# Cross-attention and gathered experts on one core: gathers earlier, twelve matrix loads paced, three steps reordered

## The chip, the cores and the metric

One NeuronCore of a Trainium2 chip runs the whole program in one launch. The metric is the device time of that launch in microseconds, lower being better; a kernel's time is the median of its runs.

## The reference, cut to what matters

```python
# x, ctx: 32 x 128 tokens of 256 channels; 8 experts, hidden width 512
x = x + attention(layernorm(x), ctx)         # per token: softmax over its own 16 heads
h = layernorm(x)
gates = softmax(h @ w_red @ normed(wg).T)    # 8 scores per token
idx, score = argmax(gates), max(gates)
o = gelu(h @ W1[idx] + b1[idx]) @ W2[idx] + b2[idx]
out = x + o * score
```

The attention is within a token: 16 heads of 16 channels attend to one another. Each of the 4096 tokens then goes through one expert.

## The kernel before, in words

**Two stages.** The first works through 32 tiles of 128 tokens (the loop over `t` in `pool_attention`, `vector_attention`, `scalar_attention`, `tensor_attention`; one tile is in several phases at a time). It writes each tile's result, with what the second stage needs of it, as 128 rows of `row_scr` in DRAM. The second stage is the expert network: the tokens are sorted by expert into 34 slots of 128 rows, slots 0 to 12 from the first 20 tiles (their order is worked out while the other tiles are still in the first stage), slots 13 to 33 from the rest. Five slots (20, 23, 26, 29, 32) are mixed: four quarters of 32 rows, each of an expert of its own. A slot of one expert takes W1 and W2 from matrices that already lie in SBUF (`w1b`, `w2`). A mixed slot takes its first quarter from them too, and for the other three `sync_quarters` loads three matrices W1 into `first` and three W2 into `second`, 512 KB each, after the routing is known; the buffers are those of the first stage, two sets that alternate.

**The steps.** All engines run through the same steps `s`, each with its own code; the first eight steps (0 to 7) lie in the last turns of the first stage's loop (`t` = 34 to 41), the others behind it. In step `s`:

- POOL (`pool_ffn`) issues the gather of a slot's rows into `gr` (`pool_gather`, six buffers; a gather into a buffer used before waits for `yo`, the output of the slot that used it) and the scatter of slot `s - 4` to `out`, which waits for that slot's `yo`. From step 15 to 19 it also gathers the biases of the mixed slots (`pool_bias`). `pool_score` raises e to the scaled score of one of the last five tiles ("power"); the tile's row store on SP (`sync_row`) waits for it.
- ACT normalizes the gathered rows of slot `s - 1` (`scalar_rows`, L1105) and applies Gelu to slot `s - 2` (`scalar_ffn`, L1135). In steps 7 to 12 it also copies W1 or the turned rows for DVE.
- PE does the up product of slot `s - 2` (`tensor_up`, L1376), transposes the rows of slot `s - 1` (`tensor_rows`, L1388) and does the down product of slot `s - 3` (`tensor_down`, L1424; it counts the semaphore `down`). In steps 11 and 12 it also multiplies one-hot matrices made by DVE (`tensor_inverse`, L1330), which gives the order of slots 13 on.
- DVE copies W1 of slot `s - 1` out of `w1b` (`vector_weights`, L941), copies the turned rows to SBUF (`vector_turned`, L952) and makes the output of slot `s - 3` (`vector_down`, L984). The second routing is cut into parts (`vector_late`) that stand between them in steps 6 to 13; `vector_early` has those of the first.

**The order** on each engine is the order of the code, and semaphores tie the engines together. A waiting instruction holds everything behind it on its engine. SP issues its DMAs in the order of its code: the first stage's, the row stores, and then `sync_quarters(j)` for the five mixed slots `j`. For `j` = 0 it waits for `texp` (the experts of the slots, the last part of the routing); for `j` > 1 the three loads of W1 wait until the up product of mixed slot `j - 2` has run, and those of W2 until its down product. For `j` = 0 and 1 nothing further is waited for:

```python
if j > 1:
    eng.wait_ge(S["up"], MIX_SLOTS[j - 2] + 1)
```

Of the kernel before, what the change touches and what calls it, by code (L numbers as in the profile page):

```python
# [17 lines left out]
QUARTERS = P // QUARTER  # L18
# [23 lines left out]
S1 = (R1 * P - NE * (P - 1)) // P + 1  # L42
# [11 lines left out]
FIRST = NT + 2  # L54
HOLD = NT - CR
ROUTE = R1 + 7
SLOTS_AT = {t: (t - FIRST,) for t in range(FIRST, LAST + 1)}
NEXT = LAST + 1 - FIRST
# [3 lines left out]
STEADY = FIRST + 2  # L62
# [2 lines left out]
BIAS_AT = NEXT + 7  # L65
INVERSE_IN = (NEXT + 3, NEXT + 4)
ROWS_FIRST = 2
TAKEN_AT = 3
MOMENTS_HELD = FIRST
DOUBLE = 3  # L70
TAKEN_BY_SCALAR = (6, 7, 8, 9, 10, 11)
SCORES_AT = NEXT - 4
EULER = 2.718281828459045
TURNED_BY_SCALAR = (7, 8, 9, 10)
LATE_UP = {NEXT - 1: (1,), NEXT: (3,), NEXT + 1: (5,), NEXT + 2: (7,), NEXT + 3: (9,), NEXT + 4: (11,)}
# [19 lines left out]
def live(t):  # L95
    return 0 <= t < NT


def slotted(s):
    return 0 <= s < NS  # L100
# [18 lines left out]
def build(nc, x, xc, wkvT, wqT, wdT, Wd, bkvq, bd, bd_col, w_redT, wgT_in, wg, W1b, W2, b2, b12, out):  # L119
# [7 lines left out]
    with es:  # L127
# [3 lines left out]
        S = {n: es.enter_context(nc.semaphore(n)) for n in SEMS}  # L131
# [238 lines left out]
        def sync_quarters(eng, j):  # L370

            if j == 0:
                eng.wait_ge(S["texp"], 1)
                eng.wait_ge(S["idg"], 1)
                eng.wait_ge(S["x2"], NT)
                eng.wait_ge(S["pvo"], NT)
                for k in range(2):
                    eng.wait_ge(S[f"st_q{k}"], NH2 // 2 * 16)
            if j > 1:
                eng.wait_ge(S["up"], MIX_SLOTS[j - 2] + 1)  # L380
            e = [eng.value_load(texp[0:1, u:u + 1], min_val=0, max_val=NE - 1) for u in units(MIX_SLOTS[j])[1:]]
            for h, e_h in enumerate(e):
                eng.dma_start(first[j % 2][h], W1b.rearrange("e p n -> (e p) n")[bass.ds(e_h * P, P), 0:KC * HID]
                              ).then_inc(S[f"first{j % 2}"], 16)
            if j > 1:
                eng.wait_ge(S["down"], MIX_SLOTS[j - 2] + 1)
            for h, e_h in enumerate(e):
                eng.dma_start(second[j % 2][h], W2.rearrange("e p n -> (e p) n")[bass.ds(e_h * P, P), :]
                              ).then_inc(S[f"second{j % 2}"], 16)

# [74 lines left out]
        def pool_attention(eng, bound):  # L465
            for t in range(-1, LAST + 1):
# [15 lines left out]
                if live(d):  # L482
                    eng.wait_ge(S["rs"], t + 2)
                    eng.tensor_scalar(cat[d % CR][:, NB_:NB_ + 1], cat[d % CR][:, EXT - 1:EXT],
                                      cat[d % CR][:, RS:RS + 1], C ** 0.5, ALU.mult, ALU.mult).then_inc(S["nb"], 1)
                if t - FIRST >= SCORES_AT:
                    pool_score(eng, HOLD + t - FIRST - SCORES_AT)
                if t == 0:
                    pool_constants(eng)
                if live(z) and t < FIRST:  # L490
# [24 lines left out]

        def pool_ffn(eng, s, bound):
            c = s - 4
            gathers = (s,) if s < DOUBLE else (s, s + 1) if s == DOUBLE else (s + 1,)
            if s + 1 != S1:
                for a in gathers:  # L520
                    pool_gather(eng, a)
            if slotted(c):
                k = c % YR
                to = (idg if c < S1 else ids)[:, column(c):column(c) + 1]
                eng.wait_ge(S["yo"], c + 1)
                eng.indirect_dma_start(out, bass.IndirectOffsetOnAxis(ap=to, axis=0),  # L526
                                       yo[k], None, bounds_check=bound,
                                       oob_is_err=False).then_inc(S[f"sca{k}"], 16)
            if s + 1 == S1:
                pool_gather(eng, S1)  # L530
            if live(HOLD + s - SCORES_AT) and s >= NEXT:
                pool_score(eng, HOLD + s - SCORES_AT)
            if 0 <= s - BIAS_AT < MIX:
                pool_bias(eng, s - BIAS_AT)

        def pool_score(eng, d):
            if d == HOLD:
                eng.wait_ge(S["filled"], 3)
            eng.wait_ge(S["scaled"], d - HOLD + 1)
            eng.tensor_tensor(cat[d % CR][:, C:C + NE], euler[:, :], gsc[:, d - HOLD, :], ALU.pow  # L540
                              ).then_inc(S["powed"], 1)
# [142 lines left out]
        def vector_attention(eng):  # L684
            for t in range(LAST + 1):
                a, s0, s1, w = t, t - 6, t - 7, t - 8
# [56 lines left out]
                for s in SLOTS_AT.get(t, ()):  # L743
                    if t > NT + 8:
                        vector_slot(eng, s)
                        continue
                    if s == 1:
                        vector_early(eng, 8)
                        expand(eng, s1 + 1)
                    vector_weights(eng, s)  # L750
                    if s == TAKEN_AT:
                        vector_early(eng, 9)
                    if live(s1 + 1) and t + 1 > STEADY:
                        expand(eng, s1 + 1)
                    vector_turned(eng, s)
                    vector_down(eng, s)
# [237 lines left out]
        def scalar_attention(eng):  # L994
# [11 lines left out]
            for t in range(LAST + 1):  # L1006
# [2 lines left out]
                    scalar_pad(eng, z)  # L1009
                if live(s1) and t in TURNED_FIRST:  # L1010
                    scalar_expand(eng, s1)
                if t == FIRST + 3:
                    scalar_rows(eng, 3)
                if live(s0):
                    eng.wait_ge(S["lsub"], s0 + 1)
                    if s0 > 0:
# [10 lines left out]
                        scalar_ffn(eng, s)  # L1027
                for s in SLOTS_AT.get(t, ()):
                    if s >= ROWS_FIRST:
                        if s != 3:  # L1030
                            scalar_rows(eng, s)
                        scalar_weights(eng, s)
                if t == MOMENTS_HELD + 1:
                    scalar_gate(eng, t - 1)
# [497 lines left out]
```

## Time and profile before

| | us |
|---|---|
| median of 3 runs | 348.45 |
| lowest and highest | 347.44, 352.26 |
| the profiled execution, in all | 347.23 |
| its span | 345.3 |

The span reaches from the first to the last instruction or transfer of the profiled execution. All times of rows are microseconds from its start. In a row of a timeline stand the start, the busy time, the engine, the line, the operation, what it writes and reads, how many instructions are merged, and in brackets the idle time before it with what ended it.

### The profile page before, as it was taken

Reading aid. Unit: us, or ns where it says so; the run is one execution under the profiler, and the core shown is the slowest. Engines: PE = TensorE matmul, PEld = TensorE weight load, DVE = VectorE, ACT = ScalarE, POOL = GpSimd, SP = SyncE. Lnnn points to the kernel's source line nnn. Section 1 sums busy time; section 2 is a strip of 40 time slices with the busy share of each in tenths; the row PEclk is TensorE's granted clock in tenths of the full one; section 3 lists DMA queues with packets and bytes.
Section 4 is the critical chain, followed back from the end, with each engine's and each line's share of the span. In section 5 each row is a group of like instructions: output and inputs, shape, how many; then the busy total and the mean of one; then the engine's idle time right before and its main releaser. Section 6 shows DMA issues by size and latency. Waiting matters only on the chain. (4 is left out here: it accounts for less than half of the span.)

```text
span 345.3 us, 10881 instructions
## 1 busy us (share of the span) xinstructions
PE 319.8 (93%) x3799; PEld 261.7 (76%) x3799; DVE 246.0 (71%) x703; ACT 183.4 (53%) x483; POOL 250.5 (73%) x386
## 2 busy tenths in 40 slices
PE   6899899999999999999789799989967899999995
PEld 5687678888888888777667588879857778768673
DVE  6645699888888888899989667885635455655652
ACT  1001567887788778868875755673313343334321
POOL 3577789999899999878888788883764665554323
PEclk9989999999999999999999999999998999999999
DMA  6799988999999999999999212421399827898500
GB/s 222 239 265 269 274 237 232 276 270 258 257 263 298 305 314 303 311 298 281 303 325 405 63 49 72 102 80 48 104 373 405 317 75 257 296 361 293 212 26 30
DMA packets 59364, 80.86 MB, mean 234 GB/s; under 512 B 36766, under 2 KB 46127, under 8 KB 59312
## 3 DMA queue, kind: packets, MB, share of 16 engines
q1 hardware_dynamic: 54864, 68.50, 65.3%
q0 software_dynamic: 3664, 10.81, 9.4%
q10 hardware_dynamic: 784, 0.87, 0.7%
q8 instruction: 31, 0.51, 0.6%
q14 instruction: 21, 0.17, 0.1%
HBM read 59.01 MB, written 21.41 MB: 233 GB/s over the span
## 5 line engine op out<-in xcount | busy, mean ns | idle before, releaser
L462 POOL TENSOR_TENSOR x<-ql,mask 128x1024 f32<-128x1024 f32 x32 | 60.6, 1893 | 2.7 <-DVE r L814 0.5
L1424 PE MATMUL bQ<-w,wA 128*128 x224 | 53.5, 382 | 1.5 <-DVE r L984 1.0
L1071 ACT ACTIVATE pad<-ql 64x512 f32<-64x512 f32 x64 | 40.0, 624 | 22.5 <-DMA ql<-qkv_scr 22.1
L526 POOL DMA_INDIRECT out<-r,ids x21 | 23.0, 1094 | 37.8 <-DVE r L984 37.1
L565 POOL DMA_INDIRECT r<-row_scr,idg x34 | 36.4, 1072 | 13.6 <-issue 13.2
L1424 PEld LDWEIGHTS bQ<-w,wA 128*128 128x128 f32 x224 | 40.5, 190 | 7.3 <-issue 3.0
L1094 ACT ACTIVATE ax<-bA,mask 128x256 f32<-128x256 f32 x91 | 36.3, 473 | 2.4 <-PE bA L1283 2.1
L1376 PE MATMUL bL<-wA,r 128*128 128x128 f32 x240 | 31.2, 286 | 5.7 <-issue 3.7
L1376 PEld LDWEIGHTS bL<-wA,r 128*128 128x128 f32 x240 | 30.0, 200 | 7.7 <-issue 5.3
L1271 PE MATMUL bQ<-wA,r 128*128 128x265 f32 x128 | 34.6, 393 | 0.3 <-DVE wA L601 0.3
L1229 PE MATMUL bY<-wD,oT 128*128 128x265 f32 x128 | 34.7, 393 | 0.0
L1175 PE MATMUL bKV<-wA,cp 128*128 128x256 f32 x128 | 34.0, 389 | 0.4 <-POOL cp L447 0.4
L952 DVE COPY wA<-bT 128x256 f32<-128x256 f32 x30 | 12.7, 424 | 30.2 <-PE bT L1388 16.7
L1172 PE MATMUL bKV<-wA,r 128*128 128x256 f32 x128 | 33.2, 381 | 0.4 <-DMA wA<-in_wkvT 0.4
L481 POOL TENSOR_TENSOR cat<-ve,half 128x2 f32<-128x2 f32 x42 | 30.3, 721 | 3.5
L1135 ACT ACTIVATE wA<-bL,r 128x128 f32<-128x128 f32 x60 | 17.1, 370 | 25.6 <-PE bL L1376 20.5
L1376 PE MATMUL bKV<-wA,r 128*128 128x128 f32 x224 | 27.9, 277 | 2.4 <-issue 1.6
L1376 PEld LDWEIGHTS bKV<-wA,r 128*128 128x128 f32 x224 | 26.5, 192 | 4.4 <-issue 2.9
L1018 ACT ACTIVATE bX<-bL 128x256 f32<-128x256 f32 x32 | 11.8, 370 | 33.5 <-DVE bL L705 32.6
L984 DVE SCALAR_TENSOR_TENSOR r<-bQ,rsc,r 128x256 f32<-128x256 f32 x33 | 16.0, 485 | 17.4 <-PE bQ L1424 8.1
L1135 ACT ACTIVATE wA<-bKV,r 128x128 f32<-128x128 f32 x56 | 15.9, 367 | 23.2 <-issue 8.5
L1175 PEld LDWEIGHTS bKV<-wA,cp 128*128 128x128 f32 x128 | 24.5, 193 | 4.8 <-POOL cp L447 1.4
(226 smaller groups left out, 724.0 us busy)
## 6 DMA issues: line engine op xcount, KB each, us to landing
qkv_scr<-qkv SPq DMA_DIRECT2D x16, 768.0 KB, 4.8
ql<-qkv_scr SPq DMA_DIRECT2D x32, 384.0 KB, 6.1
r<-in_xc SPq DMA_DIRECT2D x15, 512.0 KB, 5.9
xt<-in_W1b SPq DMA_DIRECT2D x9, 512.0 KB
row_scr<-cat SPq DMA_DIRECT2D x32, 133.5 KB
w1b<-in_W1b SPq DMA_DIRECT2D x8, 514.0 KB, 7.1
w<-in_W SPq DMA_DIRECT2D x8, 512.0 KB
xt<-in_x SPq DMA_DIRECT2D x15, 256.0 KB, 6.1
```

Of the source, the lines that this page charges most:

```text
L462: eng.tensor_tensor(quarter(kx[:, z % 2, :]), spread(ql[z // 2 % 2][:, :, z % 2, 0:HD]), mask_k, ALU.mult).then_inc(S["kx"], 1)
L481: eng.tensor_tensor(cat[d % CR][:, RS:RX + 1], ve[:, :], half2[:, :], ALU.pow).then_inc(S["rs"], 1)
L565: eng.indirect_dma_start(gr[k], None, row_scr[0:R1 * P] if a < S1 else row_scr, bass.IndirectOffsetOnAxis(ap=idg[:, column(a):column(a) + ...
L1071: i_ = eng.activation(pad[n, z % 3, :].rearrange("p (k g h d) -> p k g h d", k=2, g=NG_, h=2) [:, :, :, h, :], ql[z // 2 % 2][n, :, z % 2, ...
L1094: i_ = eng.activation(quarter(ax[:, :])[:, :, b, :], bA[:, 0:C].rearrange("p (g i) -> p g i", g=NG_), ACT.Copy, scale=mask4[:, b:b + 1])
L1135: i_ = eng.activation(hT[a % 2][:, k, :], bH[a % 2][:, k * P:(k + 1) * P], ACT.Gelu, bias=w1s[a % 2][:, KC * HID + k:KC * HID + k + 1])
L1172: eng.matmul(bKV[:, 0:C], xcT[:, a % XC, KC + k, :], wT[:, k, 0:C], start=(k == 0), stop=(k == KC - 1))
L1175: i_ = eng.matmul(bKV[:, C:2 * C], cp[a % 2][:, k, :], wT[:, k, C:2 * C], start=(k == 0), stop=(k == KC - 1))
L1229: i_ = eng.matmul(bY[:, 0:EXT], oT[:, k, :], wD[:, k, :], start=(k == 0), stop=(k == KC - 1))
L1271: i_ = eng.matmul(bQ[:, 0:EXT], xcT[:, a % XC, k, :], wT[:, k, 2 * C:3 * C + NL], start=(k == 0), stop=(k == KC - 1))
L1376: i_ = eng.matmul(bH[a % 2][:, k * P:(k + 1) * P], w1s[a % 2][:, c * HID + k * P:c * HID + (k + 1) * P], gT[a % 2][:, c, :], start=(c == 0 ...
L1424: i_ = eng.matmul(down_bank(b)[:, 0:C], hT[b % 2][:, k, :], w2[:, bass.ds(eb * (KH * C) + k * C, C)], start=(k == 0), stop=(k == KH - 1))
```

## The change

The constants of the kernel have `S1` = 13, `NEXT` = 8, `FIRST` = 34, `STEADY` = 36, `HOLD` = 27. Five things are changed.

- **Loads.** Each of the first twelve matrix loads (`j` = 0 and 1) waits on `down`. The thresholds are 11, 11, 12, 12, 13, 13, 14, 14, 15, 15, 16, 16; a threshold of 11 is reached when the down product of slot 10 has run.
- **Gathers.** From step 4 on, the gather in step `s` is that of slot `s + 2`, where it was `s + 1`; slot 5 is gathered just ahead of step 4. Slots 13 and 14 are both gathered in step 12, behind its scatter.
- **Powers.** The first power comes in step 5, where it was 4, and all five stand in `pool_ffn` behind the gather and the scatter of their step, where four stood ahead of them.
- **Rows of slot 2.** `scalar_rows` of step 3 stood at the head of turn 37 on ACT, ahead of the last Exp of the first stage. It now stands behind that Exp and the Gelu of slot 0.
- **Expand.** In step 2, DVE's expansion of the attention weights stands ahead of the copy of W1, where it stood behind it.

```diff
--- before.py
+++ after.py
@@ -65,11 +65,13 @@
 BIAS_AT = NEXT + 7
 INVERSE_IN = (NEXT + 3, NEXT + 4)
 ROWS_FIRST = 2
+EXPANDED_FIRST = (1, 2)
+PACED_FROM = S1 - 2
 TAKEN_AT = 3
 MOMENTS_HELD = FIRST
 DOUBLE = 3
 TAKEN_BY_SCALAR = (6, 7, 8, 9, 10, 11)
-SCORES_AT = NEXT - 4
+SCORES_AT = NEXT - 3
 EULER = 2.718281828459045
 TURNED_BY_SCALAR = (7, 8, 9, 10)
 LATE_UP = {NEXT - 1: (1,), NEXT: (3,), NEXT + 1: (5,), NEXT + 2: (7,), NEXT + 3: (9,), NEXT + 4: (11,)}
@@ -380,11 +382,15 @@
                 eng.wait_ge(S["up"], MIX_SLOTS[j - 2] + 1)
             e = [eng.value_load(texp[0:1, u:u + 1], min_val=0, max_val=NE - 1) for u in units(MIX_SLOTS[j])[1:]]
             for h, e_h in enumerate(e):
+                if j < 2:
+                    eng.wait_ge(S["down"], PACED_FROM + ((QUARTERS - 1) * 2 * j + h) // 2)
                 eng.dma_start(first[j % 2][h], W1b.rearrange("e p n -> (e p) n")[bass.ds(e_h * P, P), 0:KC * HID]
                               ).then_inc(S[f"first{j % 2}"], 16)
             if j > 1:
                 eng.wait_ge(S["down"], MIX_SLOTS[j - 2] + 1)
             for h, e_h in enumerate(e):
+                if j < 2:
+                    eng.wait_ge(S["down"], PACED_FROM + ((QUARTERS - 1) * (2 * j + 1) + h) // 2)
                 eng.dma_start(second[j % 2][h], W2.rearrange("e p n -> (e p) n")[bass.ds(e_h * P, P), :]
                               ).then_inc(S[f"second{j % 2}"], 16)
 
@@ -483,8 +489,8 @@
                     eng.wait_ge(S["rs"], t + 2)
                     eng.tensor_scalar(cat[d % CR][:, NB_:NB_ + 1], cat[d % CR][:, EXT - 1:EXT],
                                       cat[d % CR][:, RS:RS + 1], C ** 0.5, ALU.mult, ALU.mult).then_inc(S["nb"], 1)
-                if t - FIRST >= SCORES_AT:
-                    pool_score(eng, HOLD + t - FIRST - SCORES_AT)
+                if t == FIRST + DOUBLE + 1:
+                    pool_gather(eng, DOUBLE + 2)
                 if t == 0:
                     pool_constants(eng)
                 if live(z) and t < FIRST:
@@ -515,8 +521,8 @@
 
         def pool_ffn(eng, s, bound):
             c = s - 4
-            gathers = (s,) if s < DOUBLE else (s, s + 1) if s == DOUBLE else (s + 1,)
-            if s + 1 != S1:
+            gathers = (s,) if s < DOUBLE else (s, s + 1) if s == DOUBLE else (s + 2,)
+            if s + 2 not in (S1, S1 + 1):
                 for a in gathers:
                     pool_gather(eng, a)
             if slotted(c):
@@ -528,7 +534,8 @@
                                        oob_is_err=False).then_inc(S[f"sca{k}"], 16)
             if s + 1 == S1:
                 pool_gather(eng, S1)
-            if live(HOLD + s - SCORES_AT) and s >= NEXT:
+                pool_gather(eng, S1 + 1)
+            if s >= SCORES_AT and live(HOLD + s - SCORES_AT):
                 pool_score(eng, HOLD + s - SCORES_AT)
             if 0 <= s - BIAS_AT < MIX:
                 pool_bias(eng, s - BIAS_AT)
@@ -746,11 +753,12 @@
                         continue
                     if s == 1:
                         vector_early(eng, 8)
+                    if s in EXPANDED_FIRST:
                         expand(eng, s1 + 1)
                     vector_weights(eng, s)
                     if s == TAKEN_AT:
                         vector_early(eng, 9)
-                    if live(s1 + 1) and t + 1 > STEADY:
+                    if live(s1 + 1) and t + 1 >= STEADY and s not in EXPANDED_FIRST:
                         expand(eng, s1 + 1)
                     vector_turned(eng, s)
                     vector_down(eng, s)
@@ -1009,8 +1017,6 @@
                     scalar_pad(eng, z)
                 if live(s1) and t in TURNED_FIRST:
                     scalar_expand(eng, s1)
-                if t == FIRST + 3:
-                    scalar_rows(eng, 3)
                 if live(s0):
                     eng.wait_ge(S["lsub"], s0 + 1)
                     if s0 > 0:
@@ -1027,8 +1033,7 @@
                         scalar_ffn(eng, s)
                 for s in SLOTS_AT.get(t, ()):
                     if s >= ROWS_FIRST:
-                        if s != 3:
-                            scalar_rows(eng, s)
+                        scalar_rows(eng, s)
                         scalar_weights(eng, s)
                 if t == MOMENTS_HELD + 1:
                     scalar_gate(eng, t - 1)
```

## Rows read from the trace of the kernel before

**Rows 1.** The page, its 40 slices of the span: PE and the DMA engines.

```profile
PE   6899899999999999999789799989967899999995
...
DMA  6799988999999999999999212421399827898500
```

**Rows 2.** Busy us by stretch: sum, PE, PEld, DVE, ACT, POOL, clock, DMA, GB/s.

```profile
250.00:260.00 10.00, 6.28 (x40) 5.29 (x38) 3.22 (x8) 1.63 (x5) 6.23 (x6) 1.00 1.00 369
260.00:270.00 10.00, 9.09 (x53) 8.71 (x54) 5.60 (x16) 4.88 (x15) 5.32 (x5) 0.83 1.03 414
270.00:280.00 10.00, 8.72 (x63) 7.99 (x62) 5.14 (x13) 3.26 (x10) 6.29 (x7) 1.00 0.56 197
...
300.00:310.00 10.00, 10.00 (x93) 6.90 (x92) 5.08 (x14) 3.86 (x12) 5.63 (x6) 1.00 0.97 338
```

**Rows 3.** Timeline of PE: the up products (L1376) of slots 13 to 18.

```profile
248.32 2.02 PE L1376 MATMUL bL<-wA,r 128*128 128x128 f32 x16
...
253.35 1.95 PE L1376 MATMUL bKV<-wA,r 128*128 128x128 f32 x16
...
260.91 3.53 PE L1376 MATMUL bL<-wA,r 128*128 128x128 f32 x16 [3.66 <-issue]
...
266.22 1.95 PE L1376 MATMUL bKV<-wA,r 128*128 128x128 f32 x16
...
269.95 1.95 PE L1376 MATMUL bL<-wA,r 128*128 128x128 f32 x16
...
275.13 2.02 PE L1376 MATMUL bKV<-wA,r 128*128 128x128 f32 x16 [1.28 <-issue]
```

**Rows 4.** Timeline of DVE and ACT in the same stretch.

```profile
250.90 0.48 DVE L984 SCALAR_TENSOR_TENSOR r<-bQ,rsc,r 128x256 f32<-128x256 f32 x1 [1.79 <-remote]
...
260.34 1.14 ACT L1135 ACTIVATE wA<-bKV,r 128x128 f32<-128x128 f32 x4 [7.75 <-remote]
...
260.38 0.42 DVE L952 COPY wA<-bT 128x256 f32<-128x256 f32 x1 [5.64 <-remote]
```

**Rows 5.** Timeline of SP: issues of matrix loads.

```profile
248.50 2.20 SPq L383 DMA_DIRECT2D xt<-in_W1b  x3
...
255.94 1.48 SPq L383 DMA_DIRECT2D x<-in_W1b  x3
...
286.67 1.28 SPq L383 DMA_DIRECT2D xt<-in_W1b  x3
```

**Rows 6.** Waits from 212.9 to 232 us; columns: us in total, times, longest.

```profile
ACT r L1105 <- DMA r<-row_scr,idg: 3.1, 2, 1.8
...
DVE r L984 <- PE bQ L1424: 1.4, 1, 1.4
```

**Rows 7.** Timeline of PE from 225 to 232 us.

```profile
225.23 2.02 PE L1376 MATMUL bKV<-wA,r 128*128 128x128 f32 x16 [0.80 <-ACT wA L1135]
...
231.84 0.84 PE L1330 MATMUL bO<-x 128*128 128x44 bf16 x8 [0.64 <-DVE x L896]
```

**Rows 8.** Timeline from 190 to 196 us.

```profile
190.59 0.43 DVE L705 TENSOR_TENSOR bL<-bL,mx 128x256 f32<-128x256 f32 x1
...
191.95 0.60 ACT L1105 ACTIVATE r<-r 128x256 f32<-128x256 f32 x1 [1.42 <-DMA r<-row_scr,idg]
...
192.88 2.05 PE L1376 MATMUL bL<-wA,r 128*128 128x128 f32 x16 [1.97 <-ACT bX L1018]
...
194.13 1.14 ACT L1135 ACTIVATE wA<-bKV,r 128x128 f32<-128x128 f32 x4
...
195.52 1.99 PE L1424 MATMUL bQ<-w,wA 128*128 x8 [0.16 <-issue]
```

**Rows 9.** Waits over the whole span: POOL's scatters, columns as in rows 6.

```profile
POOL out L526 <- DVE r L984: 40.3, 21, 3.1
```

**Rows 10.** DMA queues from 257 to 260 us; columns: packets, MB, share of 16 engines.

```profile
q1 hardware_dynamic: 160, 0.59, 48.4%
q0 software_dynamic: 125, 0.52, 47.8%
```

## The prediction

> **What bounds the kernel now.** I read the slices of the page first: PE is at 9 tenths nearly everywhere, with a dent around slices 28 to 30, and there the DMA engines are full (digit 9) after six slices at 1 to 4 [rows 1]. The table by stretches sizes the dent: PE is busy 6.28, 9.09 and 8.72 us of three successive 10 us, while at 300 to 310 us it is busy 10.00 with the DMA engines no less full (0.97) [rows 2]. So a full DMA is not by itself what stops PE. Next the starts of the up products on PE [rows 3]. From 266.22 to 269.95 us a whole slot takes 3.73 us: PE works back to back, and that is its floor. The steps around it take 5.03 (248.32 to 253.35), 7.56 (to 260.91), 5.31 (to 266.22) and 5.18 (269.95 to 275.13), so they lose 1.30, 3.83, 1.58 and 1.45 us: 8.16 us together. The third loss is clock: after 3.66 us of idle PE its sixteen products take 3.53 instead of 1.95 us, and the granted clock of 260 to 270 us is 0.83 [rows 2, 3].
>
> What stops the slots: ACT's Gelu of slot 14 starts at 260.34 and DVE's copy of the turned rows of slot 15 at 260.38, both late by 5 us [rows 4], though PE had finished what they wait for by about 255.5 (the up at 253.35 plus 1.95, the two transposes right behind). The trace names no engine, only "remote", for 7.75 and 5.64 us. The same word stands at 250.90 on DVE for 1.79 us [rows 4]. SP's rows show what runs then: three matrix loads at 248.50 and three more at 255.94, each followed at once by its second half [rows 5]: twelve loads of 512 KB in 11 us. From 286.67 on SP sends three together and, by the code, the next three only after a down product: the stretch of 300 to 310 us above lies in that rhythm. No gather of the rows is late in this stretch; they are late earlier, at slots 7 and 8 (3.1 us in two waits of ACT), and there PE meets another bound behind them: it waits 0.64 us at 231.84 for DVE's one-hot matrix, and in all of 213 to 232 us DVE itself waited for PE only once, 1.4 us [rows 6, 7]. DVE with the routing work sets the end of that stretch.
>
> **The change part by part.** The sum is made against the profiled execution: 345.3 us span, 347.23 us in all; that is 1.22 below the median of 348.45. A difference of 2% (7.0 us) is about what a measurement can tell from no change.
>
> *Loads spread (SP).* No DMA is added. Each of the first twelve loads gets a wait on down. SP reaches them at 248.50, when PE starts the up of slot 13 and twelve downs are just counted: the thresholds 11, 11, 12, 12 let the first four go as now. Then two go after each down of slots 12, 13, 14 and 15, so from about 253.5 to 265 us, two per slot. Behind the waits on SP stands nothing but the next loads; the reads of the expert numbers for the second mixed slot are behind the first six loads as before. The first products that need them are those of slot 20, seven slots after its last load was let go, so no product gets late. Two loads per 3.73 us are 281 GB/s (1.05 MB), gather and scatter of a slot 72 (0.27 MB), the bias gather of these slots 105 (0.39 MB; sizes from the code): 458 GB/s, a little over the 414 that the engines moved at best [rows 2]. So the engines stay full to the end of the spreading, but the heap in the queue grows by some 0.7 MB (44 GB/s for 15 us) instead of by six loads. Later three loads and three more cost PE nothing. From both sides: if the heap is what holds DVE and ACT, the 3.83 and the 1.58 go; if it is not, 0 is gained. The first 1.30 belongs to the first loads, which don't change: I leave it, between 0 and 1.30 gained. The last 1.45 lies where bias gathers and the last loads overlap: I take half, 0.7, between 0 and 1.45. Value: 3.83 + 1.58 + 0.7 = 6.1 us; ends 0 and 8.16. What is late next is PE itself at 3.73 us a slot.
>
> *Rows of slot 2 behind the first Gelu (ACT).* Now ACT sits 1.42 us waiting for the gather and 0.60 on the rows, and only then does the last Exp; PE's up of slot 1 waits for that Exp with 1.97 us of idle [rows 8]. DVE's subtraction that Exp needs ended at 191.02, so Exp can start near 191.1 instead of at the end of the rows, 192.5: 1.4 earlier. The Gelu of slot 0 then ends at 195.27 - 1.4 = 193.9, the rows follow (0.60, to 194.5) and their transposes (0.4), and the down of slot 0 starts near 195.0 instead of 195.52: 0.5 us gained, because rows and transposes now stand between. PE has work from there on, so it stays a gain. Bounds: 0 (the gather lands later still, ACT then waits behind the Gelu) and 1.4.
>
> *Gathers.* The gather of step s is now of slot s + 2, and its buffer is that of the slot whose scatter comes next: it waits for the same output. So in the steady part it moves only from behind the scatter to before it, and the scatter leaves one gather later. POOL can bear it: its scatters waited 40.3 us for outputs, 21 times [rows 9], and the scatter's buffer is wanted four slots later. In the early part it is a real slot more, as slot 5 is gathered ahead of step 4. ACT's 3.1 us at slots 7 and 8 go; what PE lost behind them (0.80 us of idle before its up at 225.23) it would lose at 231.84 instead, since DVE has not become faster [rows 7]. Value 0; bounds 0.5 lost (a scatter that comes late once) and 0.8 gained.
>
> *Powers behind transfers.* The five powers on POOL go one step later and behind gather and scatter. Their readers are the row stores on SP, and the first gather of all tiles (slot 13) waits for the last of them; that gather is in step 12, the last power now in step 9, three slots or 11 us before. Value 0; if that cover were gone, one slot, 3.7 us.
>
> *DVE's expand before the weight copy in step 2.* Same work in another order, PE's values product gets its input sooner and the copy comes later. Both are done before the up of slot 1, where PE idled 1.97 us, of which the earlier Exp leaves 0.6 [rows 8]. Value 0, bounds 0.6 either way.
>
> Sum: 347.23 - 6.1 - 0.5 = 340.6. Timed runs stand a little above the profiled one (1.22 in the median); I add a third of it: **341.0 us**.
>
> *A rule against it.* In the stretch 257 to 260 us the hardware queue of the loads had 48.4% and POOL's software queue 47.8% of the DMA engines: the heap did not keep the others out [rows 10]. The Trainium skill ("DMA: Bandwidth & Descriptors", section on queues, rings and completion order) says that each DMA engine goes round the queues that have work, packet by packet. The trace agrees. By that rule a heap in one queue delays the others hardly more than two loads would.
>
> **Rivals.**
> A. *The heap is not the cause.* Mechanism in this kernel: the queues share evenly whatever stands in one, the engines are as full as before while the loads are spread (458 against 414 GB/s), and what holds DVE and ACT is the full engines together with the bias gathers. For it: the even shares [rows 10], and the 1.45 us late in the stretch. Against: 0.97 full at 300 to 310 without loss. It gives 347.2 - 0.5 = 346.7, measured about 347.3. (It is how the rule of the Trainium skill's "DMA: Bandwidth & Descriptors" above would have it.)
> B. *Slower: every batch costs.* The first three loads were followed by 1.30 us of loss. If each issue of loads holds DVE and ACT whatever its size, there are now five issue times (the first, and after slots 12 to 15) in place of two. At 1.79 us each, the wait seen at the first batch [rows 4], that is 8.95 us, and one fall of the clock 1.58: 10.5 against the 8.16 of now, less 0.5: 349.1. It decides from (8.16 + 0.5 - 1.58) / 5 = 1.4 us per issue. Against: the rhythm of three and three from 286.67 on, with PE at 10.00 of 10 us in it.
> C. *More goes.* All 8.16 us, the upper 0.8 of the gathers and 1.4 of the Gelu: 347.23 - 10.4 = 336.8, measured about 337.2.
>
> **How the numbers follow.** Forecast 0.50, with a range of its own of 339 to 344; A 0.22, C 0.18, B 0.07, and 0.03 for something unnamed. Range: from C at 336.5 up to A with some room, 348.0; B's middle is left out. Faster by over 2% means below 341.5: all of C, and 0.31 of the forecast's half, since 341.0 lies just under the line: 0.49. Within 2%: the rest of the forecast 0.19, A 0.22, most of B 0.06: 0.47. Slower: 0.04.
>
> **What would show it.** Right: SP's loads from 248 us on stand as four, then pairs some 3.7 us apart; the up products of slots 15 to 17 start 3.7 to 4 us apart; no "remote" wait over 2 us on DVE or ACT; the clock stays 1.00 between 250 and 270 us; ACT's Exp follows DVE's subtraction at once, and the down of slot 0 is half a microsecond earlier; no wait of ACT for gathers at slots 7 and 8, but a longer one of PE for the one-hot matrix. Wrong: the losses of slots 14 to 19 are there again at the pairs (A or B), or PE waits for matrices at slots 20 or 23.

## The result, and the profile after

The changed kernel takes 344.54 us (median of 22 runs, 341.43 to 348.00), the one before 346.64 us (22 runs, 343.22 to 352.26). The ratio is 0.9938, 95% interval 0.9916 to 0.9961: faster by 0.6%, some 2.1 us. Ratios, here and below, leave out the runs in a slower state that some executions of any kernel fall into, so they are not quite the quotients of the medians. The forecast was 341.0 us, with a range of its own of 339 to 344 that this misses; the wide range of 336.5 to 348.0 holds it. The profiled execution has a span of 342.0 us and takes 343.74 us in all.

The slices of the page after, PE and the DMA engines, beside [rows 1]:

```profile
PE   6999899999999999989878899989987989999995
...
DMA  6799889999999899998999412331299948899500
```

The dent is still there, only more even. The stretches, columns as in [rows 2]:

```profile
250.00:260.00 10.00, 8.62 (x55) 7.62 (x56) 5.38 (x14) 3.26 (x10) 6.95 (x7) 1.00 0.94 317
260.00:270.00 10.00, 8.44 (x58) 7.60 (x57) 5.18 (x16) 4.21 (x14) 7.01 (x7) 1.00 1.02 382
270.00:280.00 10.00, 8.79 (x63) 7.43 (x65) 4.84 (x13) 4.43 (x13) 6.23 (x7) 1.00 0.69 262
```

PE now does 8.62, 8.44 and 8.79 us of work where it did 6.28, 9.09 and 8.72, and the granted clock is 1.00 throughout, where it had fallen to 0.83. The up products of slots 13 to 19 on PE, against [rows 3]:

```profile
247.34 1.95 PE L1381 MATMUL bL<-wA,r 128*128 128x128 f32 x16
...
252.39 1.95 PE L1381 MATMUL bKV<-wA,r 128*128 128x128 f32 x16
...
256.99 2.02 PE L1381 MATMUL bL<-wA,r 128*128 128x128 f32 x16 [0.70 <-issue]
...
262.89 2.02 PE L1381 MATMUL bKV<-wA,r 128*128 128x128 f32 x16 [1.56 <-issue]
...
266.70 1.95 PE L1381 MATMUL bL<-wA,r 128*128 128x128 f32 x16
...
270.43 1.95 PE L1381 MATMUL bKV<-wA,r 128*128 128x128 f32 x16
...
275.53 2.02 PE L1381 MATMUL bL<-wA,r 128*128 128x128 f32 x16 [1.21 <-issue]
```

The steps take 5.05, 4.60, 5.90, 3.81, 3.73 and 5.10 us. Two are at or near the floor of 3.73; the other four still lose. What stops them bears the same name as before (timeline of DVE and ACT, against [rows 4]):

```profile
249.94 0.48 DVE L992 SCALAR_TENSOR_TENSOR r<-bQ,rsc,r 128x256 f32<-128x256 f32 x1 [2.10 <-remote]
...
256.42 1.14 ACT L1140 ACTIVATE wA<-bKV,r 128x128 f32<-128x128 f32 x4 [4.79 <-remote]
256.46 0.42 DVE L960 COPY wA<-bT 128x256 f32<-128x256 f32 x1 [2.69 <-remote]
...
262.32 1.14 ACT L1140 ACTIVATE wA<-bL,r 128x128 f32<-128x128 f32 x4 [4.28 <-remote]
262.37 0.42 DVE L960 COPY wA<-bT 128x256 f32<-128x256 f32 x1 [2.57 <-remote]
```

DVE and ACT are let go by "remote" within 0.05 us of each other, at 256.4 and at 262.3 (and once more at 275.0), and at 256.42 PE had long done its part: the up that ACT waits for ran from 252.39 to 254.34. The single stall of 7.75 us has become several of 2.1 to 4.8. Part of each is rightful waiting for the product; counted from the product's end, the signal to ACT came 5.04 us late at 260.34 before, and comes 2.08 us late at 256.42 and 3.31 us late at 262.32 now. In the trace's record of semaphores the update for the up of slot 14 itself stands at 260.31 in the kernel before, 5.01 us behind the product's end at 255.30; for slot 12, in an undisturbed step, it stands 0.01 us behind. So it is PE's signal that is late, and not ACT or DVE in acting on it. SP's rows, against [rows 5], show that the pacing itself works:

```profile
248.29 2.31 SPq L387 DMA_DIRECT2D xt<-in_W1b  x3
251.15 0.34 SPq L394 DMA_DIRECT2D x<-in_W  x1
252.72 0.85 SPq L394 DMA_DIRECT2D qkv<-in_W  x2
258.77 5.54 SPq L387 DMA_DIRECT2D x<-in_W1b  x3
264.49 2.88 SPq L394 DMA_DIRECT2D ql<-in_W  x2
267.55 0.33 SPq L394 DMA_DIRECT2D ax<-in_W  x1
```

Four loads, then two; the second slot's follow from 258.77 to 267.9, where twelve went out in 11 us before. So the loads are spread, and the losses are not gone.

The head of the second stage, against [rows 8]:

```profile
190.82 0.43 DVE L712 TENSOR_TENSOR bL<-bL,mx 128x256 f32<-128x256 f32 x1
...
191.29 0.37 ACT L1024 ACTIVATE bX<-bL 128x256 f32<-128x256 f32 x1 [0.99 <-DVE bL L712]
...
191.71 2.05 PE L1381 MATMUL bL<-wA,r 128*128 128x128 f32 x16 [0.60 <-ACT bX L1024]
...
192.97 1.14 ACT L1140 ACTIVATE wA<-bKV,r 128x128 f32<-128x128 f32 x4
...
193.99 0.61 ACT L1110 ACTIVATE r<-r 128x256 f32<-128x256 f32 x1
...
194.93 1.92 PE L1429 MATMUL bQ<-w,wA 128*128 x8
```

Exp (L1024) starts 0.04 us after DVE's subtraction is done, PE waits 0.60 us instead of 1.97 for it, the rows of slot 2 follow the Gelu, and the first down starts at 194.93 instead of 195.52. And the two places of [rows 7]:

```profile
223.43 1.95 PE L1381 MATMUL bKV<-wA,r 128*128 128x128 f32 x16
...
231.04 0.85 PE L1335 MATMUL bO<-x 128*128 128x44 bf16 x8 [1.71 <-DVE x L904]
```

ACT's waits for the gathers of slots 7 and 8 are gone, PE starts the up of slot 8 1.8 us earlier, and then waits 1.71 us (0.64 before) for DVE's one-hot matrix.

### The profile page after: what moved, and what is told of

It reads as the page before. It is cut to its first block and busy times, and to the rows that moved or that the text cites. A ratio compares the mean times of both kernels' runs of the same rounds, so it can differ in the third digit from the quotient of the medians.

```text
span 342.0 us, 10881 instructions
## 1 busy us (share of the span) xinstructions
PE 317.6 (93%) x3799; PEld 259.9 (76%) x3799; DVE 244.5 (71%) x703; ACT 183.3 (54%) x483; POOL 250.6 (73%) x386
## 5 line engine op out<-in xcount | busy, mean ns | idle before, releaser
L532 POOL DMA_INDIRECT out<-r,ids x21 | 21.5, 1025 | 19.0 <-DVE r L992 14.4
L1234 PE MATMUL bY<-wD,oT 128*128 128x265 f32 x128 | 35.4, 400 | 0.0
L1276 PE MATMUL bQ<-wA,r 128*128 128x265 f32 x128 | 33.9, 387 | 0.3 <-DVE wA L608 0.3
L1180 PE MATMUL bKV<-wA,cp 128*128 128x256 f32 x128 | 33.2, 381 | 1.0 <-POOL cp L453 1.0
L1381 PE MATMUL bL<-wA,r 128*128 128x128 f32 x240 | 29.7, 277 | 2.5 <-issue 1.9
L1381 PEld LDWEIGHTS bL<-wA,r 128*128 128x128 f32 x240 | 28.4, 192 | 4.6 <-issue 3.5
L1024 ACT ACTIVATE bX<-bL 128x256 f32<-128x256 f32 x32 | 11.9, 371 | 32.3 <-DVE bL L712 31.7
```

The lines of the kernel that those rows point to most:

```text
L1180: i_ = eng.matmul(bKV[:, C:2 * C], cp[a % 2][:, k, :], wT[:, k, C:2 * C], start=(k == 0), stop=(k == KC - 1))
L1234: i_ = eng.matmul(bY[:, 0:EXT], oT[:, k, :], wD[:, k, :], start=(k == 0), stop=(k == KC - 1))
L1276: i_ = eng.matmul(bQ[:, 0:EXT], xcT[:, a % XC, k, :], wT[:, k, 2 * C:3 * C + NL], start=(k == 0), stop=(k == KC - 1))
L1381: i_ = eng.matmul(bH[a % 2][:, k * P:(k + 1) * P], w1s[a % 2][:, c * HID + k * P:c * HID + (k + 1) * P], gT[a % 2][:, c, :], start=(c == 0 ...
```

## The experiments

The prediction's theory is that the heap of loads holds back ACT and DVE (theory 2 in the expectations of e1 and e2, whose theory 1 is PE's reads of expert numbers). Rivals: those reads; full DMA engines; the bias gathers. The table gives for each kernel the lengths of steps 13 to 18 on PE (from the start of one up product to the next) and the sum of what they lose against 3.73 us each. One profile stands behind each row, so a difference of 2 us between rows that both lose says little. In e1, e9 and e10 the first loss lies a step earlier (step 12 takes 5.03, 5.88 and 5.84 us, in the others 4.27 to 4.49), e10 goes on losing to step 29, and e1, e11 and e17 lose another 0.6 to 1.1 us in step 19.

| kernel | 13 | 14 | 15 | 16 | 17 | 18 | lost |
|---|---|---|---|---|---|---|---|
| before | 5.03 | 7.56 | 5.31 | 3.73 | 5.18 | 3.81 | 8.2 |
| after | 5.05 | 4.60 | 5.90 | 3.81 | 3.73 | 5.10 | 5.8 |
| e1_noread | 4.29 | 4.54 | 5.86 | 3.81 | 3.73 | 3.73 | 3.6 |
| e2_noload | 5.03 | 3.74 | 8.00 | 5.45 | 3.73 | 3.73 | 7.3 |
| e3_bias | 4.96 | 4.64 | 3.81 | 3.73 | 3.73 | 3.73 | 2.2 |
| e4_unpaced | 5.00 | 4.64 | 4.93 | 3.84 | 8.00 | 5.44 | 9.5 |
| e5_nobias | 5.06 | 3.73 | 3.74 | 3.73 | 3.73 | 3.73 | 1.3 |
| e6_nobias_unpaced | 5.04 | 3.73 | 3.73 | 3.73 | 3.73 | 3.74 | 1.3 |
| e7_own_rows | 4.80 | 3.92 | 5.58 | 4.58 | 7.28 | 5.46 | 9.2 |
| e8_gelu_only | 5.02 | 4.64 | 5.91 | 3.81 | 3.73 | 5.01 | 5.7 |
| e9_sp_bias | 3.81 | 3.73 | 3.73 | 3.73 | 3.74 | 3.73 | 0.1 |
| e10_thirds | 3.81 | 5.28 | 4.27 | 3.98 | 5.62 | 3.93 | 4.5 |
| e11_one_third | 5.00 | 4.75 | 4.92 | 3.96 | 5.63 | 3.89 | 5.8 |
| e12_direct | 4.96 | 3.73 | 3.73 | 3.74 | 3.73 | 3.73 | 1.2 |
| e13_row_gather | 5.04 | 3.87 | 7.96 | 5.43 | 3.73 | 3.74 | 7.4 |
| e14_before_sp | 5.06 | 4.60 | 3.80 | 3.74 | 3.73 | 3.73 | 2.3 |
| e15_sp_unpaced | 5.02 | 3.73 | 3.73 | 3.73 | 3.73 | 3.74 | 1.3 |
| e16_gathers | 4.99 | 4.60 | 4.90 | 3.88 | 8.00 | 5.47 | 9.5 |
| e17_every_second | 5.07 | 4.59 | 3.81 | 3.73 | 4.42 | 4.24 | 3.5 |
| e18_every_third | 4.99 | 4.63 | 3.80 | 3.73 | 5.18 | 3.81 | 3.8 |

### First four: neither the loads nor PE's reads

**e1_noread.**

```diff
+if S1 < b < MIX_SLOTS[0]:
+    held_t[b] = 0
-if slotted(b) and not mixed(b):
+elif slotted(b) and not mixed(b):
     held_t[b] = eng.value_load(...)
```

> The kernel after, but PE doesn't read the expert numbers of slots 14 to 19 (the down products of these six slots all use expert 0's W2, so their output is another). Theory 1: the late Gelus and copies are PE's signals that go out late, because PE's sequencer sits in its read of an expert number from SBUF while the DMA engines are full. Then the up products of slots 13 to 19 stand about 3.8 us apart, of the 5.8 us that these steps lose in the kernel after some 4 to 5 go, no wait on DVE or ACT ends by 'remote' with over 1 us, and the ratio to before is 0.980 to 0.985. Theory 2: the heap of loads or the full engines hold DVE and ACT themselves: nothing changes, ratio 0.992 to 0.996.

344.61 us, ratio 0.9926 (0.9897 to 0.9955). The stalls stay; PE's reads are not the cause.

**e2_noload.** In `sync_quarters`, for both halves of the matrices:

```diff
 if j < 2:
-    eng.wait_ge(S["down"], ...)
+    continue
```

> The kernel after without the twelve loads of the first two mixed slots (their quarters 1 to 3 use expert 0's matrices from SBUF, so slots 20 and 23 give another output). The DMA engines are then busy under half from 248 to 270 us. Theory 1 and theory 2 both expect the losses of slots 13 to 17 to go (5 us, ratio 0.980 to 0.984); a loss that stays at slots 18 and 19 belongs to the bias gathers. If the losses stay, neither holds and it is the code or the reads alone.

343.71 us, ratio 0.989 (0.9848 to 0.9932). With no matrix loads in the stretch at all (the DMA engines are 0.48 busy from 250 and 0.35 from 260 us on), a stall like that of [rows 4] is there (timeline of PE, POOL, ACT and DVE):

```profile
260.25 0.98 POOL L555 DMA_INDIRECT pad<-in_b,texp  x1 [0.31 <-issue]
260.99 1.14 ACT L1140 ACTIVATE wA<-bL,r 128x128 f32<-128x128 f32 x4 [6.19 <-remote]
...
262.40 0.42 DVE L960 COPY wA<-bT 128x256 f32<-128x256 f32 x1 [5.88 <-remote]
...
262.93 3.15 PE L1382 MATMUL bKV<-wA,r 128*128 128x128 f32 x16 [4.11 <-issue]
```

ACT and DVE stand 6.19 and 5.88 us, PE idles 4.11 us and its next up takes 3.15 instead of 1.95 us. The prediction's theory falls, and so does any that needs full engines: neither a heap nor loads that fill the engines are needed.

**e3_bias.**

```diff
-BIAS_AT = NEXT + 7
+BIAS_AT = NEXT + 12
```

> The kernel after with the five bias gathers five steps later (steps 20 to 24 in place of 15 to 19), out of the spread loads. If the sum of loads and bias gathers is what fills the DMA engines, the loss before the up of slot 19 (1.4 us) goes and some 1 to 2 us of the others: ratio 0.986 to 0.990, unless steps 20 to 24 lose it instead. If the loads alone do it: ratio as after, 0.992 to 0.996, with only the 1.4 us moved.

343.97 us, ratio 0.9933 (0.9893 to 0.9972). Steps 15 to 18 are at or near the floor although the paced loads still run there. The steps 19 to 23, where the gathers now stand, take 4.53, 4.45, 4.64, 5.34 and 6.42 us; in e5_nobias the same five take 20.31 us, 5.07 less. These losses follow the bias gathers. Step 14 still takes 4.64; more on it at e18.

**e4_unpaced.** The twelve waits on `down` are left out.

> The kernel after without the twelve waits on down: the other four edits alone. If the spreading is worth what the two traces show (2.5 of 3.3 us), the ratio is 0.997 to 1.000 and a wait of 4 to 5 us on DVE and ACT stands again near 260 us. If the spreading is worth nothing and the order edits are the gain, 0.992 to 0.995.

345.92 us, ratio 0.9942 (0.9905 to 0.9979), against 0.9938 with the pacing. Within the intervals, the gain that the change has is there without the paced loads.

### Without the bias gathers, and with other rows

**e5_nobias, e6_nobias_unpaced.** The mixed slots add other data; e6 also leaves out the twelve waits.

```diff
-eng.indirect_dma_start(bias[j], None, b12, ...).then_inc(S[f"bias{j}"], 16)
-eng.wait_ge(S[f"bias{j}"], 16)
-... bH[a % 2][:, :], bias[j][:, 0:HID],
+... bH[a % 2][:, :], w1f[:, 0:HID],
```

> The changed kernel without the five bias gathers (128 rows of 3 KB each). The mixed slots add the first 512 columns of w1b and the first 256 of b2b in place of their biases, so the output is another one; the loads stay paced. Theory 'the bias gathers hold the signals': the steps 14 to 18 run at 3.7 to 3.9 us each, only the 1.3 us of step 13 remain of the losses, and the time is 4 to 5 us below the changed kernel's (344.5 in its runs so far): 339.5 to 340.5. Theory 'full DMA engines, whoever fills them': the loads still run at two per slot, so at least half of the losses stays and the time is 342 to 344.

> As e5_nobias, but the twelve loads go in two bursts of six again (the twelve waits on down are left out). Theory 'the bias gathers hold the signals': as e5_nobias within 0.5 us, and no wait named remote over 2.1 us; then a heap of loads costs nothing. Theory 'the heap of loads holds the signals, and the bias gathers do it too': the stall of 5 to 8 us at the second burst (about 256 us) is there again, and the time is 4 us or more above e5_nobias.

337.39 us, ratio 0.9731 (0.9686 to 0.9776), and 338.83 us, ratio 0.9761 (0.9713 to 0.9809). Both have clean steps from 14 on, with and without the heap: it costs nothing there. The two profiles' spans differ by 1.3 us, and step 9, before any load, takes 6.97 us against 8.58. The gain was larger than expected: 7.1 us against the change's 344.54.

**e7_own_rows.** 128 copies of the table, and another row for each partition.

```diff
-"b12": np.concatenate((i["b1"], i["b2"]), 1),
+"b12": np.tile(np.concatenate((i["b1"], i["b2"]), 1), (P, 1)),
+after(eng.scalar_tensor_tensor(tsum[:, UNITS:], pid[:, :].broadcast_to((P, MIX)), float(NE),
+                               tsum[:, UNITS:], ALU.mult, ALU.add))
```

> The changed kernel with 128 copies of the table of biases (8 rows of 3 KB) in DRAM; the row number gets 8 times the partition added (one more DVE instruction of about 0.2 us in the last part of the routing), so that the 128 partitions of a bias gather read 128 different rows instead of at most four. The same bytes, the same number of rows, the same steps. Theory 'what holds the signals is the reading of the same few rows 128 times': the losses of steps 14 to 18 go as in e5_nobias, 339.5 to 341. Theory 'it is the bytes and packets of the bias gathers': the steps look as in the changed kernel (4.6, 5.9, 3.8, 3.7, 5.1) and the time is 344 to 345.

344.46 us, ratio 0.9915 (0.988 to 0.995), steps as bad as before. Reading the same few rows is not it.

**e8_gelu_only.**

```diff
-if t == FIRST + 3:
-    scalar_rows(eng, 3)
...
-if s != 3:
-    scalar_rows(eng, s)
+scalar_rows(eng, s)
```

> The kernel before with only one edit of the change: the rows of slot 2 on ACT behind the last Exp and the first Gelu. By the prediction this is worth 0.5 us (0 to 1.4), ratio 0.9985. If the whole gain of the change (2.1 us) is this edit: ratio 0.994. If it is the gathers, the powers or the expand: ratio 1.0.

345.76 us, ratio 0.9965 (0.9928 to 1.0002): 1.2 us faster, from 2.5 to nothing. Unpaced, it has nearly the steps of the changed kernel (5.7 lost, one profile each): that these losses are smaller than before needs no pacing.

### Queue, bytes, form

**e9_sp_bias.**

```diff
-eng.indirect_dma_start(bias[j], None, b12, ...)
+for h, e_h in enumerate(e):
+    eng.dma_start(bias[j][quarter_rows(h), :], b12[bass.ds(e_h, 1), :].broadcast_to((QUARTER, HID + C))
+                  ).then_inc(S[f"bias{j}"], 16)
```

> The changed kernel with the biases of the mixed slots brought by SP: it reads all four expert numbers of a slot and issues four DMAs of 32 rows of 3 KB in front of the slot's matrices (one row of the table, repeated over 32 partitions). The same bytes into the same buffers, 393 KB a slot, but in the hardware queue of the loads; POOL issues none. Theory 'it is the bytes that go to the bias buffers, or the full engines': losses of 4 us or more stay in steps 13 to 19, 343 to 345. Theory 'it is POOL's software queue that holds the signals while it works on the large bias gathers': the steps from 14 on run clean at 3.7 to 3.9 us, 337.5 to 339, as in e5_nobias (337.4), and both kernels are beaten by over 2%.

338.05 us (337.30 to 339.98) against 344.72 us of the kernel before on the same chip, ratio 0.982 (0.9767 to 0.9873): faster than both kernels, with nothing left out. The stretches, columns as in [rows 2]:

```profile
250.00:260.00 10.00, 10.00 (x69) 9.38 (x69) 6.22 (x18) 4.71 (x15) 6.11 (x6) 1.00 0.91 297
260.00:270.00 10.00, 10.00 (x70) 9.41 (x69) 6.05 (x17) 4.79 (x15) 6.55 (x6) 1.00 1.03 350
270.00:280.00 10.00, 10.00 (x73) 7.79 (x72) 5.59 (x15) 2.93 (x8) 5.12 (x6) 1.00 0.73 281
```

PE is busy in all of the 30 us, with the DMA engines as full as ever (0.91, 1.03, 0.73). The Trainium skill ("DMA: Bandwidth & Descriptors", section SWDGE vs HWDGE vs iDMA) has descriptors of POOL's DMAs written by software on POOL, and those of SP's made by hardware that never touches that path; no run here shows who writes them. What e9 shows is that the form on SP cost PE nothing; by e12 below plain DMAs from POOL cost next to nothing either, so that difference alone doesn't explain the stalls.

**e10_thirds.** Tables of 256 columns; a third of a bias in each of the steps 15 to 29.

```diff
-if 0 <= s - BIAS_AT < MIX:
-    pool_bias(eng, s - BIAS_AT)
+if 0 <= s - BIAS_AT < 3 * MIX:
+    pool_bias(eng, (s - BIAS_AT) // 3, (s - BIAS_AT) % 3)
```

> The changed kernel with each bias gather cut into three of 256 columns (128 rows of 1 KB, the size of a gather of rows), one in each of the steps 15 to 29: the same bytes in POOL's queue, at a third of the rate, 15 issues in place of 5. Theory 'a gather of 3 KB rows asks for more than the queue can bear, one of 1 KB rows does not': the losses of steps 14 to 18 go, each step loses under 0.3 us, 338 to 340. Theory 'every byte in POOL's queue costs': 7 us of loss, spread over steps 15 to 29, 344 to 346.

357.02 us, ratio 1.0335 (1.0276 to 1.0394): slower than either theory had it. Against e9, fifteen issues of a third cost (357.02 - 338.05) / 15 = 1.26 us each, and five of a third (e11, the same chip) (345.28 - 338.05) / 5 = 1.45. Five whole ones cost (344.54 - 338.05) / 5 = 1.30 by medians from different chips, and 0.8 by the ratios 0.9938 and 0.982. It is the issue that costs, not the byte; its price is known to between 0.8 and 1.5 us.

**e11_one_third.** Five gathers, of 256 columns only.

> The changed kernel with the five bias gathers at their steps, but of 256 of the 768 columns only: 128 rows of 1 KB each. The mixed slots add columns of w1b in place of the bias in front of Gelu and the gathered third behind the down product, so the output is another one. The number of issues is that of the change, the bytes a third. Theory 'the issue or the index costs': 7 us of loss as in the change, 344 to 345. Theory 'the bytes cost in proportion': 2.3 us of loss, 339.5 to 340. Theory 'a threshold in POOL's queue': no loss, 337.5 to 338.5.

345.28 us, ratio 1.0013 (0.9978 to 1.0049): a third of the bytes, no less loss.

**e12_direct.**

```diff
-eng.indirect_dma_start(bias[j], None, b12, bass.IndirectOffsetOnAxis(...))
+eng.dma_start(bias[j], b12[j:j + 1, :].broadcast_to((P, HID + C)))
```

> The changed kernel with the five bias gathers replaced by DMAs without an index in the same places of POOL's code: one fixed row of the table (row j for the j-th mixed slot) repeated over 128 partitions. The same bytes, buffers, issuing engine and steps; the experts are not the right ones, so the output is another one. Theory 'the indirect form (its list of indices) holds the signals': the steps are clean, 337 to 339. Theory 'the software queue with 393 KB per step holds them': steps 14 to 18 lose as in the change, 344 to 345.

339.86 us, ratio 0.9857 (0.9794 to 0.992), clean from step 14 on. The same bytes from POOL's queue without a list of indices do no harm. POOL's timeline:

```profile
253.15 1.01 POOL L532 DMA_INDIRECT out<-r,idg  x1 [0.30 <-issue]
254.15 0.71 POOL L555 DMA_DIRECT2D pad<-in_b  x1
255.17 1.02 POOL L571 DMA_INDIRECT r<-row_scr,idg  x1 [0.30 <-issue]
256.49 1.02 POOL L532 DMA_INDIRECT out<-r,idg  x1 [0.30 <-issue]
```

A plain DMA stands between the indirect ones without a gap; POOL is as busy as in the change (6.82 us of the ten from 250 and 7.67 of the ten from 260 us on, against 6.95 and 7.01). From 251.66 to 261.41 it has no pause over 0.31 us, and yet PE's steps 14 and 15 take 3.73 us each: a busy POOL alone doesn't hold the signals. Whether the plain form is harmless, or only breaks up the run of indirect ones, isn't shown.

**e13_row_gather.**

```diff
-eng.indirect_dma_start(bias[j], None, b12, bass.IndirectOffsetOnAxis(ap=texp[...], axis=0))
+eng.indirect_dma_start(bias[j][:, 0:ROW], None, row_scr, bass.IndirectOffsetOnAxis(ap=idg[...], axis=0))
```

> The changed kernel with each of the five bias gathers replaced, in its place of POOL's code, by one more gather of token rows (128 rows of 1 KB from row_scr, with a column of idg, as the gathers of rows have it). The mixed slots add columns of w1b and b2b in place of their biases, so the output is another one. Theory 'any third indirect DMA in a step holds PE's signals': steps 14 to 18 lose as in the change and as with a third of the bias (345.3): 343.5 to 345.5. Theory 'it is something of the bias gathers, their list of experts or their table': clean steps, 337 to 338.5 as with no bias gathers (337.4).

343.62 us, ratio 0.9933 (0.9899 to 0.9966). An ordinary gather of rows as third indirect DMA of a step does the same harm (timeline, then the stretch from 260 us, columns as in [rows 2]):

```profile
254.26 2.02 PE L1382 MATMUL bL<-wA,r 128*128 128x128 f32 x16
...
259.53 0.98 POOL L555 DMA_INDIRECT pad<-row_scr,idg  x1 [0.31 <-issue]
261.65 1.14 ACT L1141 ACTIVATE wA<-bL,r 128x128 f32<-128x128 f32 x4 [6.33 <-remote]
261.69 0.42 DVE L961 COPY wA<-bT 128x256 f32<-128x256 f32 x1 [4.61 <-remote]
...
262.22 3.65 PE L1382 MATMUL bKV<-wA,r 128*128 128x128 f32 x16 [3.60 <-issue]
```

```profile
260.00:270.00 10.00, 7.78 (x46) 7.58 (x47) 4.59 (x13) 3.62 (x12) 4.81 (x5) 0.83 0.76 263
```

The up that starts at 254.26 is over at 256.28; ACT hears of it at 261.65. PE idles 3.60 us, its next up takes 3.65 us, and the granted clock of that stretch is 0.83, as in [rows 2].

### What the parts are worth

**e14_before_sp, e15_sp_unpaced.** The edit of e9 on the kernel before; e9 without the twelve waits.

> The kernel before with the biases brought by SP as in e9_sp_bias (four plain DMAs of 32 rows a slot), nothing of the change. Theory 'the indirect bias gathers were the 8.2 us of steps 13 to 19, and the change is worth what its order edits bring': 338 to 341, about 2 us above e9_sp_bias (338.0). Theory 'the loads in two heaps cost something of their own': 342 or more, with steps of 5 us or more at the second heap.

> e9_sp_bias without the twelve waits on down, so the change's order edits and the biases through SP with the loads in two heaps. Theory 'pacing is worth nothing': 338.0 within 0.6 us. Theory 'pacing is worth something once the bias gathers are gone' (e6_nobias_unpaced was 1.4 us above e5_nobias, most of it in step 9, before any load): 339.2 or more, with the extra time in steps 13 to 19.

339.44 us, ratio 0.9797 (0.9748 to 0.9845), and 338.41 us, ratio 0.9758 (0.9699 to 0.9817), on one chip. Plain biases are worth about 2% on the kernel before; the order edits add 1.0 us by the medians, which the intervals don't tell from nothing. Pacing (338.05 in e9, on another chip) can't be told from nothing: in the ratios e15 is the better of the two.

**e16_gathers.** Gathers and powers alone; the rest as before.

> The kernel before with two edits of the change alone: the gathers three slots ahead and the powers behind them; loads, rows of slot 2 and expand as before. By the prediction 0 (0.8 gained to 0.5 lost), ratio 0.998 to 1.0015. If the gathers carry most of the 2.1 us of the change: 0.994 to 0.996.

346.37 us, ratio 1.0045 (1.0007 to 1.0084): no gain, perhaps a loss of 0.2 to 2.9 us.

**e17_every_second, e18_every_third.** All five gathers, spread out (n = 2 and 3).

```diff
-if 0 <= s - BIAS_AT < MIX:
-    pool_bias(eng, s - BIAS_AT)
+if 0 <= s - BIAS_AT < n * MIX and (s - BIAS_AT) % n == 0:
+    pool_bias(eng, (s - BIAS_AT) // n)
```

> The changed kernel with the five indirect bias gathers in every second step (15, 17, 19, 21, 23 in place of 15 to 19), otherwise the same: the same issues, bytes and lists. In the runs so far the held signals came 0.9 to 1.4 us after the end of a run of mostly six or more indirect DMAs that POOL issued one behind the other (gaps of 0.30 us). Theory 'only such unbroken runs hold the signals': with two indirect DMAs in every second step POOL gets pauses, runs are of five at most, and nearly all of the loss goes: 338 to 341. Theory 'each third indirect DMA costs 1.3 us wherever it stands' (e10_thirds: 15 of them, 19 us above e9_sp_bias): 344 to 345.

> As e17_every_second, but in every third step (15, 18, 21, 24, 27; the biases are used in steps 22, 25, 28, 31, 34). Theory 'only unbroken runs hold the signals': 337.5 to 339, as with the biases through SP, and steps 13 to 19 at 3.7 to 3.9 us. Theory 'each third indirect DMA costs 1.3 us': 344 to 345.

344.01 us, ratio 0.9877 (0.9837 to 0.9917), and 345.14 us, ratio 0.9964 (0.993 to 0.9998). The theory that long unbroken runs do it falls in that form. In e18 the steps with a loss are 14, 17, 20, 23 and 26, each 0.9 to 1.7 us above its like. One of them, on POOL and DVE:

```profile
273.25 0.98 POOL L572 DMA_INDIRECT r<-row_scr,idg  x1 [0.78 <-DVE r L992]
...
274.54 1.01 POOL L532 DMA_INDIRECT out<-r,ids  x1 [0.30 <-issue]
...
275.85 0.98 POOL L555 DMA_INDIRECT pad<-in_b,texp  x1 [0.30 <-issue]
...
277.14 1.02 POOL L572 DMA_INDIRECT r<-row_scr,idg  x1 [0.31 <-issue]
...
278.46 1.01 POOL L532 DMA_INDIRECT out<-r,ids  x1 [0.30 <-issue]
280.43 0.42 DVE L960 COPY wA<-bT 128x256 f32<-128x256 f32 x1 [3.09 <-remote]
```

The third DMA joins the pairs of two steps to a run of five, and the signal comes 0.96 us after its last one has ended (279.47). The same distance is seen elsewhere: 0.92 us in the kernel before (the run ends at 259.42, ACT starts at 260.34), 1.14 in e13 (260.51, 261.65). It is no rule: in the changed kernel the signals at 256.4, 262.3 and 275.0 came while POOL was in the next DMA of its run (POOL at the first two):

```profile
256.19 1.01 POOL L532 DMA_INDIRECT out<-r,idg  x1 [0.30 <-issue]
...
262.24 0.98 POOL L555 DMA_INDIRECT pad<-in_b,texp  x1 [0.31 <-issue]
```

Nor does it always take a third DMA. Step 14 takes 4.64 us in e3 and 4.60 in e14, where no bias gather is near. In e3 two pairs follow one another there without a pause, four indirect DMAs from 250.56 to 255.81 (POOL and DVE):

```profile
253.36 1.13 POOL L572 DMA_INDIRECT r<-row_scr,idg  x1 [0.30 <-DVE r L992]
...
256.36 0.42 DVE L960 COPY wA<-bT 128x256 f32<-128x256 f32 x1 [2.72 <-remote]
```

In e5 the same two pairs stand 0.77 us apart, and the step takes 3.73 us (POOL):

```profile
252.41 0.98 POOL L570 DMA_INDIRECT r<-row_scr,idg  x1 [0.77 <-DVE r L989]
```

So the 0.9 us of step 14, in e18 as in the change, can't be put down to the bias gather alone.

## Why the prediction was wrong

- **Loads spread, 6.1 us: the step that failed.** The loads went out as forecast (four, then pairs), but the heap was not the cause: the stall is there with no loads (e2) and gone with the heap still there (e6, e15). Of its 6.1 us the runs show nothing: the ratio is 0.9938 with the pacing and 0.9942 without it (e4), and the steps lose 5.8 us with it and 5.7 (e8), 8.2 (before) and 9.5 (e4) without it, where e4 and e8 differ by more than any gain. What held the signals from PE to ACT and DVE were the indirect bias gathers of the same steps, 0.8 to 1.5 us for each issue. The prediction laid the waits named "remote" beside SP's rows alone, and not beside POOL's of the same stretch. The prediction had the evidence in its own rival A, "the full engines together with the bias gathers"; half of that holds, since full engines are innocent (e9). It set the even shares of [rows 10] aside for the 300 to 310 us of [rows 2]. That stretch differs from the dent in a second thing: no bias gather runs in it.
- **Clock, 1.58 us.** The granted clock did stay 1.00 in the profile after. That isn't the pacing either: in e13, with paced loads, it is 0.83 again behind 3.60 us of idle PE.
- **The first 1.30 us.** Left alone by the prediction, rightly so; it is there in nearly every kernel, after POOL's run of six indirect DMAs for slots 13 to 15 (in the profile after 241.20 to 248.78, signal at 249.94).
- **Rows of slot 2, 0.5 us.** Right in mechanism and size: Exp follows the subtraction, the first down is 0.59 us earlier; e8 measures 1.2 us with an interval from 0 to 2.5.
- **Gathers, 0.** Right in mechanism: the 1.8 us won at slot 8 turn into 1.07 more at the one-hot matrix. Steps 6 to 9 together take 18.87 us before and 18.75 in e16. The bound of 0.5 lost may have been too narrow (e16).
- **Powers and expand, 0.** No run tried them alone; the sum of e8 and e16 doesn't reach the change's 2.1 us, and the intervals of both are some 2.5 us wide, so which edit has brought how much stays open.
- **Rival A** forecast 347.3 measured, from a median of 348.45; with later runs the kernel before stands at 346.64, and A's own saving of 0.5 gives 346.1. Still the nearest.
- **Rival B** had the right form of price, so much per issue (1.79 us against the 0.8 to 1.5 found), for the wrong DMAs.

## What to carry to other kernels

When two kinds of transfer share a stretch with stalls, take each out by itself before pacing either: leaving the loads out and moving the bias gathers by five steps told them apart in two runs. In this kernel indirect DMAs whose lists hold the same number for many rows did better as a few plain ones on another queue; the Trainium skill ("GPSIMD Engine Reference", Key points) names GpSimd as the only engine for gathers, and e9 (338.05 us) shows what it is worth not to need one. Count indirect DMAs per step, and look for runs of them without a pause, before their bytes.

## What was not expected of the hardware

A third indirect DMA per step on POOL makes PE's signals arrive at ACT and DVE up to 5.5 us late (e10: an up product ends at 278.23, its Gelu starts at 283.69), with rows of 1 KB or of 3 KB alike, while PE goes on with the products that need no answer from them. Three of them, at about 1.0 us each and 0.30 between, come to some 3.9 us by an estimate from these rows, more than a step of 3.73; two come to 2.6. So with a third POOL has no pause left. In most of the longest stalls the signal comes 0.9 to 1.4 us after such a run has ended; in the shorter ones often while POOL is still in it. POOL mostly stops because it waits for the output that DVE couldn't make, so which of the two ends the stall is not settled, nor by what path POOL's indirect DMAs reach PE's signals: the runs show that the plain form, with the same bytes from the same queue, doesn't.
